# Two more transposes ahead of the scores, a late chain moved by one pair, and fewer warm-up matmuls

**Profiler page.** How to read it: one execution, slowest core, us unless ns; L and a number is a source line. 1 busy time by engine, 2 the same in 40 slices (tenths; PEclk the granted TensorE clock), 3 DMA queues, 4 the chain that set the end, 5 groups by cost and what they waited for, 6 DMA issues and landing times.

```text
span 504.6 us, 8872 instructions
## 1 busy us (share of the span) xinstructions
PE 489.9 (97%) x3026; PEld 408.4 (81%) x3026; DVE 347.7 (69%) x905; ACT 293.7 (58%) x617; POOL 186.2 (37%) x249
## 2 busy tenths in 40 slices
PE   8999999999999999999999999999999999798997
PEld 4888888989888888788887777787777888795885
DVE  5577878776788786733736776785787623857997
ACT  1446676755566666556455564556557456366773
POOL 4234333333543336511534655543320242530221
PEclk9999999999999999999999999999999999999999
DMA  8910000000000020002600011000000000001400
GB/s 216 304 40 1 3 0 2 1 1 1 1 0 2 2 69 26 1 1 73 191 0 22 22 43 44 0 2 1 2 0 2 2 0 1 1 0 36 134 21 22
DMA packets 18769, 16.28 MB, mean 32 GB/s; under 512 B 3067, under 2 KB 14621, under 8 KB 18725
## 3 DMA queue, kind: packets, MB, share of 16 engines
q1 hardware_dynamic: 18725, 15.71, 10.7%
HBM read 15.17 MB, written 0.54 MB: 31 GB/s over the span
## 4 chain that ended last, share of the span: by engine, by line
PE 79%; DVE 11%; ACT 4%; issue 3%; POOL 1%; DMA 1%; SPq 0%; ACTq 0%; DVEq 0%; POOLq 0%
PE psum L1467 68%; PE psum L1652 6%; PE psum L1698 3%; DVE pT_lo L1198 3%; ACT pT_hi L853 1%; DVE xhat L959 1%; DVE neg_max L1175 1%; PE psum L1478 1%; DMA F_b2e<-F_b2e_dram 1%; ACT probs L844 1%; DVE bn L948 0%; DVE x L1415 0%; ACT h_full L736 0%; POOL rstd L491 0%; DVE f_bias L1019 0%
## 5 line engine op out<-in xcount | busy, mean ns | idle before, releaser
L844 ACT ACTIVATE probs<-psum,neg_max 128x592 f32<-128x592 f32 (+4 forms) x128 | 82.2, 642 | 84.8 <-DVE neg_max L1175 84.5
L1175 DVE TENSOR_REDUCE neg_max<-psum 128x1 f32<-128x592 f32 (+4 forms) x128 | 79.9, 626 | 37.0 <-PE psum L1467 36.5
L535 POOL TENSOR_SCALAR probs<-probs,rdenom 128x589 f32<-128x589 f32 x64 | 48.8, 763 | 93.6 <-DVE rdenom L1192 93.6
L1467 PE MATMUL psum<-k_hi,q_hi 128*128 128x296 f32 (+1 forms) x192 | 70.5, 367 | 2.0 <-ACT probs L844 1.6
L1198 DVE TENSOR_TENSOR pT_lo<-psum,pT_hi 128x512 fp32r<-128x512 f32 (+1 forms) x80 | 53.1, 680 | 25.9 <-ACT pT_hi L853 25.6
L736 ACT ACTIVATE h_full<-psum,M_b 128x512 f32<-128x512 f32 x64 | 43.7, 688 | 32.6 <-PE psum L1467 28.3
L1467 PE MATMUL psum<-k_hi,q_lo 128*128 128x296 f32 (+1 forms) x192 | 58.9, 307 | 0.0
L1467 PE MATMUL psum<-k_lo,q_hi 128*128 128x296 f32 (+1 forms) x192 | 58.7, 306 | 0.0
L1467 PE MATMUL psum<-z_hi,w_hi 128*128 128x512 f32 x120 | 55.1, 460 | 0.9 <-ACT h_full L736 0.4
L853 ACT CAST pT_hi<-psum 128x512 fp32r<-128x512 f32 (+1 forms) x80 | 45.1, 585 | 9.5 <-PE psum L1652 9.5
L1467 PE MATMUL psum<-z_hi,w_lo 128*128 128x512 f32 x120 | 47.8, 398 | 0.0
(11 more groups left out here) (265 smaller groups left out, 1070.5 us busy)
## 6 DMA issues: line engine op xcount, KB each, us to landing
M_w<-M_w_dram SPq DMA_DIRECT2D x8, 256.0 KB, 2.6
g_bc<-g_rows SPq DMA_DIRECT2D x8, 256.0 KB, 3.8
F_W1e<-F_W1e_dram SPq DMA_DIRECT2D x4, 256.0 KB, 2.7
F_W2e<-F_W2e_dram SPq DMA_DIRECT2D x4, 256.0 KB, 2.9
x<-x_dram SPq DMA_DIRECT2D x2, 256.0 KB, 3.2
X_WqT<-X_WqT_dram SPq DMA_DIRECT2D x1, 512.0 KB, 7.2
X_WkT<-X_WkvT_dram SPq DMA_DIRECT2D x1, 512.0 KB, 8.6
X_WvT<-X_WkvT_dram SPq DMA_DIRECT2D x1, 512.0 KB, 5.1
```

The source lines that it names most:

```text
L535: g.tensor_scalar(probs[hd.p][:, i, 0:S + C], probs[hd.p][:, i, 0:S + C], rdenom[:, hd.p, i:i + 1], 1.0, ALU.mult, ALU.mult).then_inc(prob ...
L844: a.activation(dst, src, ACT.Exp, bias=neg_max[:, hd.p, i:i + 1], accum_out=sums[:, hd.p, i:i + 1]).then_inc(exp_done, 1)
L1175: v.tensor_reduce(neg_max[:, hd.p, i:i + 1], scores, axes, ALU.max, negate=True).then_inc(max_ready, 1)
L1467: return nc.tensor.matmul(out, lhsT, rhs, start=start, stop=stop, skip_group_check=True)
```

**Old kernel.**

| what | value |
|---|---|
| median of 3 runs | 506.16 us (504.23 to 507.34) |
| profiled execution, its own time | 506.36 us |
| its span, first to last instruction | 504.6 us |
| mean granted TensorE clock | 0.997 |
| PE busy | 489.9 us, 97% |
| PEld, DVE, ACT, POOL busy | 81%, 69%, 58%, 37% |
| PE in the chain that ended last | 79% |
| X passes, 57 to 240 us | PE busy 180.85 of 183 us |
| M, 420 to 440 us | PE busy 17.37 of 20 us |
| M, 440 to 460 us | PE busy 18.19 of 20 us |

**Computes.**

```python
# X: 8 heads of 128; keys and values come from 512 tokens and 77 context rows
sim = jnp.einsum('bhid,bhjd->bhij', q * DH ** -0.5, k)
attn = jax.nn.softmax(sim, axis=-1)
out = jnp.einsum('bhij,bhjd->bhid', attn, v)
...
# E, then M: 8 experts with 512 hidden units, the best two of a token are kept
x = x + _L1_xattn_ref(_layernorm(x), ctx, ctx, mask, ...)     # E
lang_probs = softmax(x @ lang_w.T + lang_b)                   # M, on the layer norm of x
router_logits = x @ router_w.T + router_b + 0.1 * expert_weights(lang_probs)
top_p, top_i = top_k(softmax(router_logits), 2)
h = gelu(einsum('bsd,edh->bseh', x, w1) + b1)
expert_out = einsum('bseh,ehd->bsed', h, w2) + b2
```

**Patch.**

`WARM` goes from 22 to 17. In each X pass the transposes of the fourth chunk come before the second score tile of the next head instead of behind the second weighing. Of the late chain, the items from the layer norm's statistics for M on (`stats M`) come one pair sooner: statistics after pair 18 instead of 20, `hat` 20 instead of 22, `turnx` 22 instead of 24, router 24 instead of 26, then 26, 28, 32 and 34. The halves of the second weights stand at pairs 4, 8, 12, 22, 26, 36, 38, 42 of GpSimd's order; before, at 6, 10, 14, 18, 22, 26, 30, 34. The wait inside `w2_split` is the same.

```diff
-WARM = 22
+WARM = 17
...
-M_AT = [*range(6, 32, 2), 34, 36]
-M_LATE = {2: M_CHAIN_ITEMS[1]} | dict(zip(M_AT, M_CHAIN_ITEMS[2:]))
+M_AT = [2, *range(6, 20, 2), 18, *range(20, 30, 2), 32, 34]
+M_LATE = {n: [item for at, items in zip(M_AT, M_CHAIN_ITEMS[1:]) if at == n for item in items] for n in M_AT}
+W2_AT = [4, 8, 12, 22, 26, 36, 38, 42]
...
             def m_pair(n):
 
-                u = n // NM - 1
-                if n % NM and 0 <= u < NE:
-                    return w2_split(u)
-                e = u - NE
+                if n in W2_AT:
+                    w2_split(W2_AT.index(n))
+                e = n // NM - 1 - NE
                 if n % NM or not 1 <= e <= NE - 2:
                     return
-                pool.wait_ge(y_added, u + 1)
+                pool.wait_ge(y_added, NE + e + 1)
...
+                x_turn(gh, 3)
                 scores(gh + 1, 1) if more else follow(do, X_FILL[1])
                 x_weigh(gh, 1)
-                x_turn(gh, 3)
                 scores(gh + 1, 2) if more else follow(do, X_FILL[2])
```

**Predicted.** TensorE was taken to bound the kernel; start -0.9, X passes -0.5, longer normalisation wait +1.3 and idle given back -1.5 us summed to -1.6 us, 504.6 us, range 500.5 to 507.5.

**After the run.** About level: a run takes 0.45% more time than it did.

The changed kernel took 507.99 us (median of 12 runs, 506.60 to 509.06), the kernel before 505.23 us beside it (12 runs, 504.23 to 507.34). The ratio is 1.0045, 95% interval 1.0031 to 1.0058: slower by about 2.3 us. The prediction was 504.6 us, range 500.5 to 507.5; the time lies above the range. The profiled execution took 507.63 us, with a span of 505.9 us against 504.6 us before.

What follows compares the result with a forecast made beforehand.

Steps and rivals of the forecast that it cites:

- The collision stays: Late chain: GpSimd's weight split still starts when VectorE's normalisation does, which was put at 432.6 to 437.3 us.
- the wait was forecast at 3.9 us: Late chain: TensorE asks for the normalisation one pair sooner, its wait grows to about 3.9 us, 1.3 us lost.
- The clock loss "stays": Behind the normalisation wait: granted clock 0.91 over 20 us, a loss of 1.8 us, taken as unchanged.
- the likely case: Whole kernel: the summed forecast of -1.6 us, 504.6 us; within 1% given 0.83.
- the case for slower: Longer wait lengthens half-clock stretch by 2 us, fifth chunk's transposes wait 0.2 us in 16 passes: about 510 us.
- The X passes, forecast 0.5 us faster: X passes: fewer changes between transposes and score matmuls may save, a later second score tile may cost; 0.5 us gain.
- a way to end slower: X passes' part in the about 510 us case: fifth chunk's transposes wait 0.2 us in each of 16 passes.
- 1.5 us back behind the wait: TensorE's 1.8 us idle at 440 to 460 us, partly while VectorE serves the router: 1.5 us given back.
- The start, forecast 0.9 us faster: Kernel start: five fewer warm matmuls save at most 0.94 us before the first transposes; 0.9 us taken.

**Why the prediction was wrong.**

**The main cause.** The change made the kernel 2.3 us slower (ratio 1.0045) because TensorE comes to the second sequence's normalisation for the last block 3.1 us sooner, while VectorE is done only 1.6 us sooner: GpSimd still splits weights beside it, so that four instructions take 4.73 us instead of 1.11. TensorE's wait grew from 2.63 to 4.12 us, and the clock loss that follows such a wait comes on top. With GpSimd's split held back until the normalisation was done, the changed kernel took 502.50 us and the kernel before, treated alike, 502.30 us: 5.5 us and 3.3 us less, and nothing measurable left between them (each ratio has an interval of some 1.2 us to either side): the other gains and losses of the change, told below, cancel. In the two profiles the meeting cost 1.5 us more in the wait and 1.7 us more in the clock behind it (half clock cost 3.4 us after and 1.7 us before). The clock's part varies from one execution to the next and was not taken away alone, so how the two share the 2.2 us is not shown.

**The collision stays: right.** The prediction read from GpSimd's order that the split stated for pair 22 has nothing left to wait for and starts with the normalisation. It did, 0.06 us ahead of it. The normalisation was forecast from 432.6 to 437.3 us and ran from 432.82 to 437.55; the wait was forecast at 3.9 us and was 4.12.

**The clock loss "stays": the first step that failed.** The prediction read 1.8 us of lost clock behind the wait in one profile and kept it for the longer wait, so that its sum had no term for the clock. With a wait of 2.63 us the loss was 1.7 us in the kernel before and nothing in the kernel with only fewer warm matmuls; with a wait of 4.12 us it was 3.4 us in the changed kernel and 1.7 us in the kernel with only the late chain moved. The mean granted clock of every run shows that more was lost on the whole: in the kernel before it was 0.996 or 0.997 in 22 of 29 runs and 1.000 in the other 7, in the changed kernel 0.992 in 8 of 12 runs and never above 0.997. The averages, 0.9975 and 0.9933, make 1.3 and 3.4 us over the span, an estimate of 2.1 us more. A loss that grows with the wait belonged in the sum of the likely case, not only in the case for slower.

**The X passes, forecast 0.5 us faster: the second step that failed, in sign.** The passes became 1.28 us longer; with the transposes' order changed alone they grew by the same 1.26 us, and the kernel took 506.43 us, ratio 1.0014 (0.9997 to 1.0032): the forecast gain lies outside the interval, a loss at the end is not shown by it. The four transposes were put ahead of a score tile for which VectorE was waiting. Its maximum came later in the pass, and with it the next low half in VectorE's order, which the last chunk's transposes need: 14 waits for 3.7 us instead of 6 for 2.0. The waits for ScalarE's probabilities grew as well, from 5.6 to 6.7 us, and the shares were not separated. The prediction granted that the later score tile may cost a little, but took a gain that no row stood for, and named this wait only as a way to end slower.

**1.5 us back behind the wait: right by itself, but a return wait was missed.** The prediction counted on most of the 1.8 us of TensorE's waits near 455 us. Of these 0.25 us was left, and TensorE made up 2.9 us there in all. But 0.73 us of them had been a meeting too, of GpSimd's split of the last expert's weights with VectorE's split of the hidden values, and the change only moved it: the new pairs put that split behind GpSimd's first addition of outputs, to 470.5 us, with a wait of 0.72 us and 1.0 us lost in all. With that split put ahead of the addition the time was the same (ratio 1.0048), with a wait of 1.03 us at 456 us instead: in all three places the two met.

**The start, forecast 0.9 us faster: right in these two executions.** The first transposes began 0.89 us sooner, and with fewer warm matmuls alone the kernel took 504.67 us, 1.1 us less (ratio 0.9963 to 0.9996). Over all eight profiles the gain is smaller: with 17 warm matmuls they began at 7.75 to 7.83 us, with 22 at 7.77 to 8.88.

The Trainium skill's page "SBUF — State Buffer", section "Who interferes with whom", says that GpSimd and VectorE share one port pair as an exclusive lock, and that, when a VectorE instruction in a two-port mode (`tensor_scalar` can enter one) meets a GpSimd instruction, whoever issues first blocks the other fully. The trace agrees in the effect: each of the four normalising instructions took 1055 to 1419 ns beside GpSimd in the changed kernel and 340 to 346 ns without it in the two kernels with the engines kept apart. Which mode they ran in no run here shows.

**What to carry to other kernels.**

A wait behind a slowed engine does not get shorter by asking for its result earlier: find what slows it (an instruction that takes three times its usual time is the sign), and take that away before moving the chain. A place stated in one engine's list is an order and no time: work whose wait is already fulfilled starts at once, here at the worst moment. Transposes that look like filler can make a pass longer, here 16 passes by 1.3 us, when they stand ahead of work that another engine is waiting for.

**What the runs showed that was not expected.**

Most of the spread of the runs hangs on one wait. The kernel before ran from 504.39 to 507.40 us in 29 runs; without the wait at the normalisation it ran from 502.10 to 502.55 in 4, with the granted clock at 1.00 there in its profile. The clock is a good part of it: the 7 runs with a mean granted clock of 1.000 took 504.39 to 505.66 us, the 22 with 0.996 or 0.997 took 505.38 to 507.40. Behind the same wait of 2.63 us the granted clock fell to half for a while in the kernel before (1.7 us lost) and not at all in the profiled execution with fewer warm matmuls alone.

The start moves too, whatever the number of warm matmuls. The windows give a granted clock of 1.00 there in every profile, but in the eight profiles here the distance from one warm matmul's weight load to the next falls from 0.43 to 0.20 us, as if from half to full clock, at times from 4.2 to 7.2 us. With 22 of them the first transposes began at 8.66 us in one profile and at 7.77 us in another, where VectorE's tile and not the warm matmuls released them (the kernel with only the late chain moved).

The Trainium skill's page "TensorE: Matmul & The Clock Gate", section "Part 1: The HAM clock gate", says that the warm-up varies from run to run of one kernel. The profiles here agree, by the 3 us between 4.2 and 7.2, and show a granted clock that varies in the same way behind a wait in mid-kernel.
